# Graph attention on eight cores: x and the first weights on two DMA queues, the other q and k weights in two parts, and a new layout of slots

## The chip, the cores and the metric

One Trainium2 chip, all 8 cores, each with 2 of the 16 samples and its own copy of the weights. The cores don't talk to each other. The time is device microseconds of the slowest core. TensorE is called PE, VectorE DVE, ScalarE ACT, GpSimd POOL and SyncE SP below, as in the profile.

## What is computed

```python
h = relu(layernorm(x))                       # x: (16, 512, 512) f32, no weights in the norm
q, k, v = h @ Wq.T, h @ Wk.T, h @ Wv.T       # split into 16 heads of 32
a = q @ k.T * 512 ** -0.5 + (adj + adj)      # adj: (16, 512, 512), the same for all heads
p = softmax(where(row of a is not all 0, a, -inf)), 0 where that is nan
x + (p @ v, heads put together) @ Wo.T
```

## The kernel before

Everything is f32; where a product needs more precision than one pass of the rounded type gives, each operand is split into a rounded part (hi) and the rest (lo), and three products are made: hi by hi, lo by hi, hi by lo. A projection of 128 x 512 outputs is so 12 matmuls (4 blocks of the contraction, 3 parts) of 512 columns each; the text calls one of them a product. ACT makes the rounded part (`round_w`, `round_hT`, ...), DVE or POOL the rest (`split_w`, `split_hT`, ...).

The attention of a core is 128 units of (sample, chunk of 4 heads, 128-row tile, head), in this order; a chunk is 16 units, n = 0 to 7 counts them over both samples. For unit g PE makes the scores (L625), DVE adds adj and takes the row maximum in one instruction (L786), ACT takes the exponential and its sum (L949). The first 8 units of a chunk are turned by DVE in 32 x 32 blocks (`turn_blocks`, L798) and put in place by 12 DMAs (`exchange`, L431) and 4 POOL copies; the other 8 are transposed by PE (L633) and copied by DVE or ACT (L803, L955). Then PE weighs v with them (L671), and what comes out is scaled, split and multiplied by Wo (`o_rows`, L600), and the residual is added by DVE (L839). q and k of a chunk are split by POOL and laid out as a stack by 12 DMAs (`fill_stack`, L444).

Engines run their own instruction streams in order and wait for each other by semaphores. Their order is written out as slots: in slot s each engine does its part of unit s or of one some slots back, and what else the plans at the top of the file put there. `QK_PLAN[(sample, chunk)]` holds for q and for k the first slot, how many of the 12 products go in it and in each slot after it, the slot of ACT's copy and that of POOL's split. `V_PLAN` (first slot, counts, copy) and `O_PLAN` (first slot, counts, DVE's addition) are alike, `BLOCK_LAGS` says how many slots behind a unit its turn comes, and `COPIES_BY_VECTOR` which PE-transposed units of a chunk DVE copies. PE makes the scores of unit s + 2 at the head of slot s, three banks in a ring, so it starts at slot -3.

Ahead of the slots is the start. x of sample 0 comes in four tiles of 128 rows (`load_x`, L396); DVE takes statistics (`row_stats`, L733 to L737), POOL the inverse deviation, DVE normalises (L742), PE transposes (L612, `transpose_h`), ACT writes hT_hi with the relu (L917), DVE hT_lo (L750). DVE does tiles in the order stats 0, stats 1, normalise 0, stats 2, normalise 1, stats 3, normalise 2, split 0, normalise 3, split 1 to 3. PE fills the time with products that nobody reads (`unused_products`, L680): 11 and 1 ahead of transpose 0, 7 ahead of transpose 1, 7 after it. Then it makes q and k of chunk 0 (`first_qk`, L542), in 12 groups of 4 matmuls of 256 columns, by half of hT and by part, with the transposes of tiles 2 and 3 between the first of them, then v of tiles 0 and 1 (`v_rows`, L576), and enters slot -3. The other q and k products are L528.

All DMAs are issued by SP, each about 0.4 to 0.6 us of SP's time, on one queue that the 16 DMA engines serve: x 0, x 1, first q weights (chunk 0, `load_qk`, L405), x 2, x 3, first k weights; then, after a wait for x 2, both halves of Wv (L409), q's other three chunks in one, adj 0 (L402); after the transposes x 1 of sample 1, k's other three chunks, the stack of chunk 0, adj 1, and so on down the list in the diff. ACT rounds q's and k's other chunks ahead of slot 0 in one instruction of 1536 elements each; DVE splits q's, POOL k's.

The first weights of q and k are staged in `swapped`, which exchange 0 writes later, and so waits for their splits. `staged` gives the place; `weights_ready` is PE's wait for them.

Of the kernel before, what the change touches and what calls it, by code (L numbers as in the profile page):

```python
# [1182 lines left out]
```

## Time and profile before

| | us |
|---|---|
| median of 2 runs (216.14 to 216.28) | 216.21 |
| profiled execution, all told | 216.71 |
| its span, slowest core (core 3) | 214.8 |
| spans of the eight cores | 211.0 to 214.8 |
| PE busy in the span of core 3 | 201.5 (94%) |
| DVE busy | 171.2 (80%) |
| ACT busy | 150.4 (70%) |
| POOL busy | 104.1 (48%) |

A profile is of one execution; its span runs from the first to the last instruction of a core, and the rest of its time lies around it. Matmuls are pipelined, so a busy PE isn't PE at its peak. "Idle before, releaser" is the time that an engine stood still ahead of an instruction and what ended that. The granted clock is TensorE's, as a share of 2.4 GHz.

### The profile page before, as it was taken

What the parts mean: (1) busy time and instruction counts of PE and PEld (TensorE: products, weight loads), DVE (VectorE), ACT (ScalarE), POOL (GpSimd) and SP (SyncE); (2) the same over time, 40 slices, a digit from 0 to 9 for tenths busy, and PEclk for the clock granted to TensorE, in tenths of its full rate; (3) what the DMA queues carried; (4) which work ended last, traced back from release to release, by engine and by line L of the source; (5) the groups of instructions that cost most, each with busy time, mean ns of one, the idle gap of its engine ahead of it and who ended that gap; (6) DMA issues with size and microseconds to landing.
All of it is one profiled execution on the core that took longest, in us unless ns stands there. A gap on an engine that the chain in (4) does not pass through costs nothing.

```text
span 214.8 us, 4643 instructions; the slowest of 8 cores (211.0 to 214.8 us)
## 1 busy us (share of the span) xinstructions
PE 201.5 (94%) x1464; PEld 156.7 (73%) x1464; DVE 171.2 (80%) x423; ACT 150.4 (70%) x357; POOL 104.1 (48%) x139
## 2 busy tenths in 40 slices
PE   7599989999999999999999999999999979979994
PEld 7499668888866887688778867786677546647773
DVE  2473815999999879998998699889999997993163
ACT  2234744658796989688767997897887699676530
POOL 1270061558710892099179537952793183058200
PEclk9969999999999999999999999999999999997999
DMA  5589488278882587687859886999686987029615
GB/s 116 177 232 352 111 189 278 88 173 209 205 208 67 120 193 181 148 185 181 211 140 215 196 199 224 209 240 232 147 195 182 214 201 176 0 60 210 180 55 187
DMA packets 18504, 38.06 MB, mean 177 GB/s; under 512 B 3760, under 2 KB 4016, under 8 KB 18480
## 3 DMA queue, kind: packets, MB, share of 16 engines
q1 hardware_dynamic: 18480, 37.76, 69.7%
q8 instruction: 12, 0.20, 0.4%
q14 instruction: 12, 0.10, 0.2%
HBM read 10.49 MB, written 2.10 MB: 59 GB/s over the span
## 4 chain that ended last, share of the span: by engine, by line
PE 78%; DVE 8%; DMA 5%; SPq 4%; issue 3%; ACT 1%; DVEq 0%
PE proj_ps L528 18%; PE s_ps L625 13%; PE o_ps L671 12%; PE t_ps L633 12%; PE proj_ps L576 8%; PE proj_ps L600 5%; DMA rows<-in_x 3%; SPq L431 3%; PE s_ps L542 3%; DVE ring L786 2%; DVE turned L798 2%; PE s_ps L600 2%; DMA swapped<-turned 2%; PE t_ps L643 2%; PE o_ps L680 1%
## 5 line engine op out<-in xcount | busy, mean ns | idle before, releaser
L949 ACT ACTIVATE ring<-ring,neg_max 128x512 f32<-128x512 f32 x128 | 92.2, 721 | 25.6 <-DVE neg_max L786 25.2
L786 DVE CUSTOM_DVE_ANT_0 ring<-s_ps,adj_sb 128x512 f32<-128x512 f32 x128 | 83.8, 675 | 13.9 <-PE s_ps L625 13.6
L625 PE MATMUL s_ps<-qk_stack 96*128 96x512 f32 x128 | 54.5, 449 | 2.9 <-DVE neg_max L786 2.5
L798 DVE STREAM_TRANSPOSE turned<-ring 128x512 f32<-128x512 f32 x64 | 42.5, 693 | 1.4 <-DMA swapped<-turned 1.4
L633 PE MATMUL t_ps<-ident,ring 128*128 128x128 f32 x256 | 39.2, 276 | 1.8 <-ACT pT L955 1.6
L633 PEld LDWEIGHTS t_ps<-ident,ring 128*128 128x128 f32 x256 | 31.1, 141 | 10.7 <-ACT ring L949 2.9
L1089 POOL COPY swapped<-turned 32x1024 f32<-32x1024 f32 x32 | 33.1, 1035 | 3.5 <-POOL qk_parts L1104 0.8
L625 PEld LDWEIGHTS s_ps<-qk_stack 96*128 96x128 f32 x128 | 23.7, 190 | 11.2 <-DVE neg_max L786 6.3
L955 ACT ACTIVATE pT<-t_ps 128x512 f32<-128x512 f32 x38 | 22.4, 589 | 6.0 <-PE t_ps L633 5.8
L949 ACT ACTIVATION_READ_ACCUMULATOR ring<-ring,neg_max 128x1 f32 x128 | 24.4, 191 | 0.0
L803 DVE COPY pT<-t_ps 128x512 f32<-128x512 f32 x26 | 17.9, 689 | 7.6 <-PE t_ps L633 7.2
L1064 POOL TENSOR_TENSOR wq_lo<-oT,wq_hi 128x512 fp32r<-128x512 f32 x3 | 3.8, 1278 | 19.8 <-ACT wq_hi L974 19.8
L1056 POOL TENSOR_TENSOR r_row<-r_small 128x512 f32<-128x512 f32 (+2 forms) x10 | 8.8, 876 | 9.4 <-DVE r_small L814 5.1
L1018 POOL TENSOR_TENSOR rstd<-var_eps,norm_power 128x1 f32<-128x1 f32 x8 | 5.3, 664 | 12.7 <-DVE var_eps L737 12.6
L1111 POOL CAST qk_parts<-k_raw 128x512 fp32r<-128x512 f32 x7 | 4.3, 610 | 13.9 <-DMA qk_stack<-qk_parts 13.5
L733 DVE BATCH_NORM_STATS2 stats<-rows 128x6 f32<-128x512 f32 x8 | 5.5, 689 | 6.6 <-DMA rows<-in_x 6.6
L786 DVE DVE_READ_ACCUMULATOR2_ANT neg_max<- 128x1 f32 x128 | 10.6, 83 | 0.0
L680 PE MATMUL o_ps<-ident 128*128 128x128 f32 x52 | 9.2, 352 | 1.5 <-POOL ident L1117 1.5
L576 PE MATMUL proj_ps<-wv_lo,hT_hi 128*128 128x512 f32 x32 | 9.9, 396 | 0.4 <-DVE wv_lo L762 0.4
L1064 POOL TENSOR_TENSOR oT_lo<-oT,oT_hi 128x512 fp32r<-128x512 f32 x4 | 5.2, 1295 | 9.6 <-ACT oT_hi L974 9.6
L680 PEld LDWEIGHTS o_ps<-ident 128*128 128x128 f32 x52 | 8.7, 262 | 1.5 <-POOL ident L1117 1.5
L528 PE MATMUL proj_ps<-hT_hi,wq_hi 128*128 128x512 f32 x28 | 9.0, 402 | 0.9 <-ACT v_first L944 0.9
(110 smaller groups left out, 370.8 us busy)
## 6 DMA issues: line engine op xcount, KB each, us to landing
qk_stack<-qk_parts SPq DMA_DIRECT2D x96, 128.0 KB, 2.4
swapped<-turned SPq DMA_DIRECT2D x96, 128.0 KB, 2.3
rows<-in_x SPq DMA_DIRECT2D x8, 256.0 KB, 4.9
adj_sb<-in_adj SPq DMA_DIRECT2D x8, 256.0 KB, 4.3
v_first<-in_x SPq DMA_DIRECT2D x8, 256.0 KB, 3.3
out<-v_first SPq DMA_DIRECT2D x7, 256.0 KB, 2.5
turned<-in_wv SPq DMA_DIRECT2D x2, 512.0 KB, 6.4
wo_stage<-in_wo SPq DMA_DIRECT2D x4, 256.0 KB, 4.6
```

Source lines behind the costliest of these rows:

```text
L528: mm = nc.tensor.matmul(out_ps, lhs[part == 1](k), rhs[part == 2](k), start=(i == 0), stop=(i == STEPS - 1))
L576: mm = nc.tensor.matmul(proj_bank("v", s, nt), operands[0][part == 1](k), operands[1][part == 2](k), start=(i == 0), stop=(i == STEPS - 1))
L625: nc.tensor.matmul(s_ps[:, g % (AHEAD + 1), :], stack[:, 0, j, nt * P:(nt + 1) * P], stack[:, 1, j, :], start=True, stop=True).then_inc(sc ...
L633: mm = nc.tensor.transpose(t_bank("p", g)[:, m * P:(m + 1) * P], ring[:, g % RING, m * P:(m + 1) * P], ident[:, :])
L671: mm = nc.tensor.matmul(o_ps[j * HD:(j + 1) * HD, first * P:end * P], v_sb[s][:, m, h * HD:(h + 1) * HD], moving, start=(m == 0), stop=(m ...
L680: nc.tensor.matmul(o_ps[:, 0:P], ident[:, :], ident[:, :], start=True, stop=True)
L786: nc.vector.tensor_tensor_reduce(ring[:, g % RING, :], s_ps[:, g % (AHEAD + 1), :], adj_sb[:, nt, :], -2.0, 3e38, ALU.add, ALU.min, neg_ma ...
L798: nc.vector.transpose(turned_by_unit[:, u], ring[:, g % RING, :]).then_inc(blocks_T, 1)
L803: nc.vector.tensor_copy(pT_of(g), t_bank("p", g)).then_inc(pT_copied, 1)
L949: nc.scalar.activation(ring[:, g % RING, :], ring[:, g % RING, :], ACT.Exp, bias=neg_max[:, g % UNITS:g % UNITS + 1], scale=-1.0, accum_ou ...
L955: nc.scalar.activation(pT_of(g), t_bank("p", g), ACT.Copy).then_inc(pT_copied_act, 1)
L1089: nc.gpsimd.tensor_copy(by_quad[1][quad, r], by_quad[0][quad, r]).then_inc(kept, 1)
```

## The change

x's four tiles are loaded first on SP's queue; ACT issues the loads of the first q and k weights on its own. SP waits for x 0 instead of x 2 ahead of Wv. q's and k's other chunks come as chunk 1 (ahead of the slots) and chunks 2 and 3 (behind the stack of chunk 0), and are rounded and split in two parts, the second ones by ACT and POOL in slots 2 and 3. The twelve first groups of q and k have another order. DVE normalises x tile 3 ahead of all splits of hT, and POOL waits for all four normalised tiles before it splits weights. PE waits for weights at chunk 2 too. The plans of slots and SP's list are new. The diff, cut:

```diff
-BLOCK_LAGS = (4, 3, 3, 3, 2, 2, 1, 1)
-
-COPIES_BY_VECTOR = ((2, 3), (1, 2, 6), (0, 1, 2, 4, 6, 7), (0, 1, 2, 4), (1, 2, 4), (1, 2, 4, 5), (0, 2))
-LAST_COPIES_BY_VECTOR = (2, 3, 4, 11, 14)
-
-
-QK_PLAN = {(0, 1): ((-2, (11, 0, 1), 1, 1), (0, (2, 2, 8), 3, 8)),
-           (0, 2): ((7, (3, 8, 1), 10, 10), (6, (6, 6), 8, 18)),
-           (0, 3): ((9, (1, 5, 5, 0, 1), 14, 24), (13, (2, 0, 10), 16, 26)),
-           (1, 0): ((23, (2, 5, 1, 0, 4), 28, 36), (29, (3, 0, 5, 1, 3), 34, 35)),
-           (1, 1): ((39, (1, 6, 1, 0, 0, 0, 4), 46, 56), (46, (1, 6, 3, 0, 2), 51, 51)),
-           (1, 2): ((60, (2, 6, 4), 63, 68), (62, (3, 0, 6, 2, 1), 67, 73)),
-           (1, 3): ((67, (1, 1, 0, 0, 10), 72, 89), (71, (1, 0, 1, 7, 0, 0, 0, 0, 3), 80, 98))}
+BLOCK_LAGS = (4, 3, 2, 2, 2, 2, 1, 1)
+
+COPIES_BY_VECTOR = ((2,), (1, 2, 4, 6), (1, 2, 4, 6, 7), (0, 1, 2, 4), (1, 2, 4), (2, 4, 5), (0, 2))
+LAST_COPIES_BY_VECTOR = (1, 2, 3, 5, 7, 9, 12, 13, 14, 15)
+
+
+QK_PLAN = {(0, 1): ((-2, (6, 4, 2), 1, 1), (2, (12,), 3, 3)),
+           (0, 2): ((6, (4, 7, 1), 9, 9), (3, (4, 6, 0, 2), 7, 17)),
+           (0, 3): ((8, (3, 2, 5, 0, 1, 1), 14, 24), (13, (3, 2, 7), 16, 23)),
+           (1, 0): ((34, (5, 2, 0, 1, 4), 39, 39), (27, (1, 0, 3, 1, 0, 5, 0, 2), 35, 35)),
+           (1, 1): ((40, (5, 1, 1, 0, 2, 3), 46, 54), (47, (2, 4, 0, 5, 0, 1), 53, 53)),
+           (1, 2): ((58, (1, 0, 0, 9, 2), 63, 68), (62, (2, 1, 4, 1, 2, 1, 1), 69, 69)),
+           (1, 3): ((68, (1, 0, 7, 4), 72, 92), (71, (1, 0, 0, 7, 0, 0, 0, 0, 4), 80, 88))}
 
 V_PLAN = {(0, 1): (-3, (8,), 0),
-          (0, 2): (-3, (6, 6), 0),
-          (0, 3): (2, (1, 3, 6, 1, 1), 7),
-          (1, 0): (22, (10, 2), 24),
-          (1, 1): (34, (8, 1, 0, 0, 3), 39),
-          (1, 2): (50, (1, 2, 5, 3, 0, 0, 1), 57),
-          (1, 3): (56, (6, 5, 0, 0, 1), 61)}
...
-O_PLAN = {(0, 0): (79, (2, 4, 1, 2, 0, 0, 0, 0, 3), 88),
-          (0, 1): (87, (1, 9, 0, 1, 1), 92),
-          (0, 2): (91, (2, 0, 3, 1, 1, 1, 0, 4), 99),
-          (0, 3): (98, (1, 7, 1, 0, 0, 1, 1, 0, 0, 0, 0, 0, 1), 111)}
-
...
-NORM_PLAN = ((8, 14), (9, 16), (12, 18), (13, 20))
-
-HT_PLAN = ((16, 16, 18), (18, 18, 20), (18, 20, 22), (22, 22, 23))
+          (0, 2): (-3, (1, 11), 0),
+          (0, 3): (0, (2, 0, 10), 3),
+          (1, 0): (22, (8, 4), 24),
+          (1, 1): (23, (4, 5, 0, 0, 3), 28),
+          (1, 2): (52, (4, 5, 0, 0, 3), 57),
+          (1, 3): (56, (2, 4, 6), 59)}
+
+O_PLAN = {(0, 0): (80, (5, 0, 4, 0, 0, 0, 0, 2, 1), 89),
+          (0, 1): (88, (4, 7, 0, 1), 92),
+          (0, 2): (91, (2, 0, 1, 2, 0, 3, 0, 0, 3, 0, 1), 102),
+          (0, 3): (101, (6, 0, 1, 3, 1, 0, 0, 0, 0, 1), 111)}
+
+LAST_O_PLAN = {0: (111, 118, 125, 132),
+               1: (119, 120, 120, 132),
+               2: (125, 126, 127, 139),
+               3: (125, 133, 140, 141),
+               4: (126, 128, 141, 146)}
+
+NORM_PLAN = ((5, 13), (6, 17), (9, 18), (13, 18))
+
+HT_PLAN = ((16, 16, 18), (18, 18, 21), (18, 21, 22), (22, 22, 23))
...
+W_PARTS = ((1, 2), (2, 4))
+W_REST_AT = {'q': 2, 'k': 3}
...
+LAST_PART = {"q": 1, "k": 1}
...
-            def load_qk(k, w, first, last, done):
-                sp.dma_start(staged(k, first, last), w[:, first:last]).then_inc(done, 16)
+            def load_qk(k, w, part):
+                chunks = W_PARTS[part]
+                sp.dma_start(staged(k, *chunks), w[:, slice(*chunks)]).then_inc(w_in[k][part], 16)
...
-            load_x(0, 0)
-            load_x(0, 1)
-            load_qk("q", wq, 0, 1, w_first_in["q"])
-            load_x(0, 2)
-            load_x(0, 3)
-            load_qk("k", wk, 0, 1, w_first_in["k"])
-
-            sp.wait_ge(x_in[2], 16)
+            for nt in range(NT):
+                load_x(0, nt)
+
+            sp.wait_ge(x_in[0], 16)
             load_v(0)
             load_v(1)
-            load_qk("q", wq, 1, CHUNKS, w_in["q"])
+            load_qk("q", wq, 0)
             load_adj(0, 0)
+            load_qk("k", wk, 0)
+            fill_stack(0, 0)
+            load_qk("q", wq, 1)
+            load_qk("k", wk, 1)
+            load_adj(0, 1)
             sp.wait_ge(hT_made, NT)
             load_x(1, 1)
-            load_qk("k", wk, 1, CHUNKS, w_in["k"])
-            fill_stack(0, 0)
-            load_adj(0, 1)
-            load_x(1, 2)
-            load_adj(0, 3)
             load_x(1, 0)
             load_adj(0, 2)
             load_wo(0)
             load_x(1, 3)
+            load_adj(0, 3)
+            load_x(1, 2)
             fill_stack(0, 1)
             exchange(0)
             fill_stack(0, 2)
+            load_wo(1)
             exchange(1)
-            load_wo(1)
             fill_stack(0, 3)
             exchange(2)
             fill_stack(1, 0)
...
             load_adj(1, 2)
             load_residual(0, 0)
             load_adj(1, 3)
+            load_wo(3)
             load_wo(2)
-            load_wo(3)
             exchange(4)
+            fill_stack(1, 2)
+            load_residual(0, 3)
             load_residual(0, 1)
             load_residual(0, 2)
-            load_residual(0, 3)
-            fill_stack(1, 2)
             exchange(5)
+            store(0, 0)
             store(0, 1)
-            store(0, 0)
             fill_stack(1, 3)
+            exchange(6)
             store(0, 2)
-            exchange(6)
+            load_residual(1, 1)
+            store(0, 3)
+            load_residual(1, 3)
             load_residual(1, 2)
+            load_residual(1, 0)
             exchange(7)
-            store(0, 3)
-            load_residual(1, 0)
-            load_residual(1, 3)
-            load_residual(1, 1)
...
-                done = (w_first_hi, w_first_lo) if chunk == 0 else (w_hi_done, w_lo_done)
-                pe.wait_ge(done[part][which], 1)
+                if chunk == 0:
+                    pe.wait_ge((w_first_hi, w_first_lo)[part][which], 1)
+                else:
+                    pe.wait_ge((w_hi_done, w_lo_done)[part][which], min(chunk, 2))
...
-                                          stop=(half == 1 and part == 2 and k == KT - 1))
-                if half == 1 and part == 2:
+                                          stop=((half, part, k) == (1, LAST_PART[which], KT - 1)))
+                if (half, part) == (1, LAST_PART[which]):
...
-                    if s == 0 and c == 1:
+                    if s == 0 and c in (1, 2):
...
             first_qk("q", 0, 0)
             transpose_h(0, 2)
             first_qk("k", 0, 0)
-            transpose_h(0, NT - 1)
+            transpose_h(0, 3)
             first_qk("q", 0, 2)
+            first_qk("k", 0, 2)
+            first_qk("q", 1, 0)
+            first_qk("k", 1, 0)
             first_qk("q", 0, 1)
-            first_qk("q", 1, 0)
-            first_qk("k", 0, 2)
-            first_qk("k", 1, 0)
+            first_qk("q", 1, 2)
             first_qk("q", 1, 1)
-            first_qk("q", 1, 2)
+            first_qk("k", 1, 2)
             first_qk("k", 0, 1)
             first_qk("k", 1, 1)
-            first_qk("k", 1, 2)
...
             normalise(0, 2)
-            split_hT(0, 0)
             normalise(0, 3)
-            split_hT(0, 1)
-            split_hT(0, 2)
-            split_hT(0, 3)
+            for nt in range(NT):
+                split_hT(0, nt)
             split_first_q()
             split_first_k()
             split_wv(0)
             split_wv(1)
-            split_w("q")
+            split_w("q", 0)
...
+            def load_first_qk(k, w):
+                act.dma_start(staged(k, 0, 1), w[:, 0:1]).then_inc(w_first_in[k], 16)
...
+            load_first_qk("q", wq)
+            load_first_qk("k", wk)
...
-            round_w("q")
+            round_w("q", 0)
             copy_v(0, 0)
-            round_w("k")
+            round_w("k", 0)
...
+                for k, at in W_REST_AT.items():
+                    if slot == at:
+                        round_w(k, 1)
...
+            pool.wait_ge(h_done, NT)
             split_first_w("q")
             split_first_w("k")
-            split_w("k")
+            split_w("k", 0)
             for slot in range(SLOTS + CU + PER):
+                for k, at in W_REST_AT.items():
+                    if slot == at:
+                        split_w(k, 1)
```

## Rows read from the trace of the kernel before

**Rows 1.** Cores: span and mean granted clock of each.

```profile
core 0: 213.7 us, clock 0.992
...
core 3: 214.8 us, clock 0.984
...
core 5: 214.7 us, clock 0.992
```

**Rows 2.** Windows of core 3, busy us (and instructions) by engine.

```profile
core 3: us, PE busy (x) PEld busy (x) DVE busy (x) ACT busy (x) POOL busy (x), PEclk, DMA share, GB/s
...
12.00:16.00 4.00, 4.00 (x25) 4.00 (x25) 2.73 (x4) 1.03 (x3) 3.27 (x3) 0.64 0.89 266
...
24.00:28.00 4.00, 3.62 (x16) 2.69 (x16) 2.61 (x2) 2.25 (x3) 0.18 (x1) 1.00 0.87 202
28.00:32.00 4.00, 3.14 (x15) 2.24 (x14) 0.70 (x2) 1.79 (x4) 3.31 (x1) 1.00 0.82 191
...
40.00:60.00 20.00, 20.00 (x109) 16.71 (x107) 19.65 (x53) 14.45 (x36) 13.17 (x18) 1.00 0.75 174
...
140.00:160.00 20.00, 18.98 (x148) 13.93 (x146) 19.54 (x49) 16.80 (x43) 12.31 (x16) 1.00 0.88 203
```

**Rows 3.** Timeline of core 3, the start: start, length, what, idle before it.

```profile
5.83 0.54 DVE L742 TENSOR_SCALAR rows<-rows,mean_var,rstd 128x512 f32<-128x512 f32 x1
...
9.20 0.69 DVE L733 BATCH_NORM_STATS2 stats<-rows 128x6 f32<-128x512 f32 x1 [2.83 <-DMA rows<-in_x]
...
10.81 0.66 PE L612 MATMUL proj_ps<-ident,rows 128*128 128x128 f32 x4 [2.16 <-DVE rows L742]
...
11.30 3.03 PE L680 MATMUL o_ps<-ident 128*128 128x128 f32 x14
...
12.73 1.41 DVE L742 TENSOR_SCALAR rows<-rows,mean_var,rstd 128x512 f32<-128x512 f32 x1
```

**Rows 4.** Timelines of core 0 (first two lines) and core 1 (third), the start.

```profile
7.39 0.69 DVE L733 BATCH_NORM_STATS2 stats<-rows 128x6 f32<-128x512 f32 x1 [1.16 <-DMA rows<-in_x]
...
9.50 1.73 PE L680 MATMUL o_ps<-ident 128*128 128x128 f32 x14
...
10.41 0.69 DVE L733 BATCH_NORM_STATS2 stats<-rows 128x6 f32<-128x512 f32 x1 [4.43 <-DMA rows<-in_x]
```

**Rows 5.** DMA of core 3, 0 to 12 us, 40 slices: busy tenths, GB/s.

```profile
DMA  0000000069999990038865698999764300001967
GB/s 0 0 0 0 0 0 0 27 273 403 362 382 280 259 48 0 20 14 164 89 82 89 171 287 273 355 396 362 294 260 171 143 27 14 0 0 27 96 150 150
```

**Rows 6.** Core 3, products round scores 0 and 1: chain (two), then timeline.

```profile
25.00 3.92 PE proj_ps L576 x16
...
36.32 1.83 PE proj_ps L528 x8
...
31.40 1.21 PE L528 MATMUL proj_ps<-hT_hi,wq_hi 128*128 128x512 f32 x4 [0.86 <-ACT v_first L944]
```

**Rows 7.** Window of core 3 from unit 1 to unit 15, columns of rows 2.

```profile
34.50:55.50 21.00, 21.00 (x101) 17.33 (x100) 20.38 (x53) 15.13 (x37) 12.88 (x16) 1.00 0.72 193
```

**Rows 8.** Exchange 4's landings and the next turn: cores 0, 0, 3, 3.

```profile
DMA to landing us min/median/max: 3.5/3.8/6.5
...
142.64 1.30 DVE L798 STREAM_TRANSPOSE turned<-ring 128x512 f32<-128x512 f32 x2 [2.34 <-ACT ring L949]
...
DMA to landing us min/median/max: 3.5/3.6/4.5
...
143.70 1.30 DVE L798 STREAM_TRANSPOSE turned<-ring 128x512 f32<-128x512 f32 x2 [0.18 <-DMA swapped<-turned]
```

**Rows 9.** SP's issues of a stack in core 3; the page's unit and turn groups.

```profile
22.77 7.67 SPq L444 DMA_DIRECT2D qk_stack<-qk_parts  x12
...
L786 DVE CUSTOM_DVE_ANT_0 ring<-s_ps,adj_sb 128x512 f32<-128x512 f32 x128 | 83.8, 675 | 13.9 <-PE s_ps L625 13.6
...
L798 DVE STREAM_TRANSPOSE turned<-ring 128x512 f32<-128x512 f32 x64 | 42.5, 693 | 1.4 <-DMA swapped<-turned 1.4
```

More of the change, by code:

```diff
@@ L73 @@
+O_PLAN = {(0, 0): (80, (5, 0, 4, 0, 0, 0, 0, 2, 1), 89),
[3 rows of a table added]
+LAST_O_PLAN = {0: (111, 118, 125, 132),
[5 more added lines that the diff above has]
+HT_PLAN = ((16, 16, 18), (18, 18, 21), (18, 21, 22), (22, 22, 23))
 WEIGH_BLOCKS_AT, WEIGH_AT, WEIGH_LAST_AT = 14, 6, 6
 WEIGH_LAST_BLOCKS_AT = 9
-FINISH_AT = {'invert': 3, 'spread': 6, 'copy': 6, 'normalise': 8, 'round': 8}
@@ L77 @@
-FINISH_LAST_AT = {'invert': 4, 'spread': 6, 'copy': 7, 'normalise': 7, 'round': 8, 'split': 9}
-FINISH_LAST_BLOCKS_AT = {'invert': 1, 'spread': 6, 'copy': 7, 'normalise': 10, 'round': 10, 'split': 12}
-ROUND_WO_AT = (63, 67, 76, 85)
+FINISH_AT = {'invert': 3, 'spread': 6, 'copy': 7, 'normalise': 8, 'round': 8}
+FINISH_LAST_AT = {'invert': 3, 'spread': 6, 'copy': 7, 'normalise': 7, 'round': 7, 'split': 10}
+FINISH_LAST_BLOCKS_AT = {'invert': 1, 'spread': 6, 'copy': 7, 'normalise': 10, 'round': 10, 'split': 11}
@@ L174, in graph_attention @@
         w_first_in = {k: sem(f"w{k}_first_in") for k in "qk"}
-        w_in = {k: sem(f"w{k}_in") for k in "qk"}
+        w_in = {k: [sem(f"w{k}_in{part}") for part in range(2)] for k in "qk"}
         wv_in = [sem(f"wv_in{half}") for half in range(2)]
@@ L423, in exchange @@
                         sp.wait_ge(w_first_lo[k], 1)
-                        sp.wait_ge(w_lo_done[k], 1)
+                        sp.wait_ge(w_lo_done[k], 2)
                 else:
@@ L751, in split_hT, with split_w @@
                                                in1=f(hT_hi[:, :, cols]), op0=ALU.max, op1=ALU.subtract).then_inc(hT_lo_done, 1)
-            def split_w(k):
-                dve.wait_ge(w_hi_done[k], 1)
-                nc.vector.tensor_tensor(w_lo[k][:, 1:], staged(k, 1, CHUNKS), f(w_hi[k][:, 1:]), ALU.subtract).then_inc(w_lo_done[k], 1)
+            def split_w(k, part):
+                chunks = W_PARTS[part]
+                dve.wait_ge(w_hi_done[k], part + 1)
+                nc.vector.tensor_tensor(w_lo[k][:, slice(*chunks)], staged(k, *chunks), f(w_hi[k][:, slice(*chunks)]),
+                                        ALU.subtract).then_inc(w_lo_done[k], 1)
             def split_wv(half):
@@ L891, in round_first_w, with round_w @@
                 nc.scalar.activation(w_hi[k][:, 0:1], staged(k, 0, 1), ACT.Copy).then_inc(w_first_hi[k], 1)
-            def round_w(k):
-                act.wait_ge(w_in[k], 16)
-                nc.scalar.activation(w_hi[k][:, 1:], staged(k, 1, CHUNKS), ACT.Copy).then_inc(w_hi_done[k], 1)
+            def round_w(k, part):
+                chunks = W_PARTS[part]
+                act.wait_ge(w_in[k][part], 16)
+                nc.scalar.activation(w_hi[k][:, slice(*chunks)], staged(k, *chunks), ACT.Copy).then_inc(w_hi_done[k], 1)
             def round_wv(half):
@@ L1023, in split_first_w, with split_w @@
                                         ALU.subtract).then_inc(w_first_lo[k], 1)
-            def split_w(k):
-                pool.wait_ge(w_hi_done[k], 1)
-                nc.gpsimd.tensor_tensor(w_lo[k][:, 1:], staged(k, 1, CHUNKS), f(w_hi[k][:, 1:]),
+            def split_w(k, part):
+                chunks = W_PARTS[part]
+                pool.wait_ge(w_hi_done[k], part + 1)
+                nc.gpsimd.tensor_tensor(w_lo[k][:, slice(*chunks)], staged(k, *chunks), f(w_hi[k][:, slice(*chunks)]),
                                         ALU.subtract).then_inc(w_lo_done[k], 1)
@@ L1072, in keep_diagonal @@
                         pool.wait_ge(w_first_lo[k], 1)
-                        pool.wait_ge(w_lo_done[k], 1)
+                        pool.wait_ge(w_lo_done[k], 2)
                 else:
```

6 lines of the change are left out of this document (1 added, 5 removed).

## The prediction

> **What bounds the kernel now.** Read the cores first [rows 1]: the time is that of the slowest core, and 0, 3 and 5 lie within 1.2 us of each other (213.7 to 214.8), so a gain on one core alone is worth little. The windows of core 3 come next [rows 2]: TensorE (PE) is busy all of 40 to 60 us and 18.98 of 20 us at 140 to 160, where VectorE (DVE) is busy 19.54. So PE sets the pace in the middle, both engines do late, and PE is idle only at the start: 24 to 32 us hold 1.24 us of idle (4.00 - 3.62 and 4.00 - 3.14). A later start of PE is kept to the end. So I read the start line by line.
>
> On core 3 DVE waits 2.83 us for the third x tile, until 9.20. Because DVE takes the statistics of tile 2 before it normalises tile 1, the transpose of tile 1 starts only at 10.81, after 2.16 us of idle PE; the 14 unused products behind it then take 3.03 us [rows 3], against 1.73 us on core 0 [rows 4]. The granted clock in 12 to 16 us is 0.64 of full [rows 2]: part of that stretch ran at 1.2 instead of 2.4 GHz, after an idle PE. That costs core 3 about 3.03 - 1.73 = 1.3 us. On core 0 tile 2 came at 7.39, on core 1 at 10.41 [rows 4]. In what the DMA moved on core 3 [rows 5], 40 slices of 0.3 us, x tiles 0 and 1 pass at 259 to 403 GB/s until 4.2 us; then eight slices hold 0 to 164 GB/s, some with idle DMA engines (digits 0): that is the first q weights' turn, and x tiles 2 and 3 stand behind it in one queue. After it they and the k weights pass, and the queue runs dry near 9.6 us. Part (a) of the change is about this stall.
>
> **The change part by part.** The profiled execution took 216.71 us for a span of 214.8 (1.9 outside it). The runs' median, 216.21, is 0.5 lower. I sum in the span of core 3 and then take off 214.8 and add 216.2.
>
> (a) *x alone on SyncE's queue, first q and k weights on ScalarE's.* ScalarE has nothing to do then, so its two issues cost nothing. No row shows two queues at work, so bounds: if the weights took nothing from x, tile 2 would be there when DVE gets to it, and the 2.83 us of idle DVE go [rows 3]. If x tile 2 lands behind the k weights as well, it is later by their data time: 256 KB at the 143 to 294 GB/s of the last full slices [rows 5], say 220, is 1.2 us. The idle DMA engines after 4.2 us say that there is room for x while the weights are slow; but both queues end in the same DMA engines. No row is nearer to one end, so I take the middle, (-2.8 + 1.2)/2: **-0.8**, tile 2 at 8.4 on core 3. By the same rule core 1 (4.43 us of idle) gains 1.6 and core 0 (1.16 us) nothing [rows 4].
>
> (b) *DVE normalises tile 3 before it splits hT, and POOL waits for h_done before it splits weights.* The normalise took 1.41 us beside POOL's subtraction where that of tile 0 took 0.54 [rows 3]; it also moves ahead of one split. Most is slack: PE has products in between. The order of the first products keeps q complete at the ninth group of 12 and k at the twelfth. I take **-0.2** (bounds 0 and 0.54 - 1.41 = -0.9).
>
> (c) *Slots of the start.* Before: 14 v products between slot -3's start and score 0, 17 more before score 1. After: 9 and 17. A product costs 3.92/16 = 0.245 or 1.83/8 = 0.23 us [rows 6]. Score 0 so comes 5 x 0.23 = 1.15 us earlier, but the products are only moved. What goes is a wait: q (0,1) waited 0.86 us for a bank that ScalarE copies only after the first exponential [rows 6]; that copy now comes 1.15 us earlier while PE has as many products in front (20 = 14 + 6 before, 9 + 11 after). So -0.86. ScalarE's rounding of one chunk instead of three is off the path too (ScalarE waits more than it works there), and the remaining rounds in slots 2 and 3 meet a ScalarE busy 1.79 of 4 us at 28 to 32 [rows 2]; POOL's two splits in slots 2 and 3 are needed only by chunk 2. Given back: from unit 1 to unit 15 DVE was busy 20.38 of 21.00 us [rows 7], so a hole in its work there isn't made good. The new plan puts 12 k and 10 v products into slot 2: 22 x 0.23 = 5.1 us of PE between scores 4 and 5, with units 2, 3, 4 and three turns, 3 x 0.68 + 3 x 0.69 = 4.1 us, for DVE [rows 9]. DVE has started 1.15 us earlier for unit 0 and 1.15 + 0.86 for unit 1, which covers the hole of 1.0, but not where a load is late as well. Sum of (c): **-0.5** (bounds -0.9 and +2).
>
> (d) *SyncE's order round exchange 4.* Now three residual loads (768 KB) are issued right behind exchange 4; its slowest transfer on core 0 lands 6.5 us after its issue, where the median is 3.8, and DVE sits idle 2.34 us before the turn of chunk 5; on core 3 the slowest is 4.5 us and the idle is 0.18 [rows 8]. The new order puts the 12 stack transfers of (1,2) between, which are issued one per 0.6 us, so the loads start 7 us later (7.67 us for such a dozen [rows 9]). Gain on core 3 **-0.2**, on core 0 up to -2.3. That is why core 0 has room. Exchange 7 now follows the residual loads of sample 1 instead of preceding them; those wait for stores that are out long before it, so I take 0 (a late one would delay the last chunk by what it lacks).
>
> (e) *The other slots.* The sum of the products is the same. DVE makes one copy fewer (0.6 us) in chunk 5, inside 140 to 160 us where it is busy 19.54 of 20 [rows 2]; ScalarE has the room (16.80). Three copies more in the last chunk fall where DVE has nothing else. I take **-0.3** (bounds -1 and +1; each slot can hit a late releaser).
>
> Sum on core 3: -0.8 - 0.2 - 0.5 - 0.2 - 0.3 = -2.0, so 216.2 - 2.0 = **214.2 us**. Cores 0, 1 and 5 come out lower by the same sums (core 0: -0.2 - 0.5 - 2.3 - 0.3 = -3.3 from 213.7), so core 3 stays the slowest.
>
> **The rivals.** *x runs free.* The weights do not hold x at all, or come late because ScalarE's table load is placed ahead of their issues. For it: the idle DMA engines [rows 5]. Against it: they all share 16 engines. Then tile 2 brings 2.8 on core 3 instead of 0.8, PE's idle before 10.8 us goes and with it the 1.3 us at the low clock; the first k weights, which the queue delivers up to 9.6 us now, then limit and take back some 0.9. 214.2 - 2.0 - 1.3 + 0.9 = **211.8**.
>
> *The two queues take turns, and x waits (slower).* Place: the rings of the 16 DMA engines from 2 to 10 us. x tile 0 is interleaved with q, tile 1 with k, so tile 1 comes when 1 MB has landed instead of 0.5 MB, and tile 2 behind all the weights. Normalising tile 1 is then 1.2 us later than now, and PE is idle from 6 to 12 us, so that the low clock covers the first products too: they and the transposes take some 7 us at full clock, and if half of that runs at half speed it adds about 1.7 beyond the 1.3 of now. 216.2 + 1.2 + 1.7 - 1.2 for (b) to (e) = **217.9**. It decides as soon as tile 1 lands behind tile 2's present time. For it: the 256 KB of q filled some 2.4 us of slow slices on core 3 [rows 5], and nothing in the code gives x priority. Against it: total bytes are the same.
>
> The Trainium skill (DMA: Bandwidth & Descriptors, section "Queues, rings and completion order") says that each DMA engine goes round-robin between queue rows, packet by packet, which is this rival's mechanism; the same page ("Issuing engines are not separate DMA queues") has it that a second issuing engine saves only issue time. No row of this trace has a second queue of loads, so it can't be checked before the change runs.
>
> *DVE starves in slots 2 to 8.* The 22 products leave a hole of 5.1 - 4.1 = 1.0 us, and unit 4 may wait for adj (0,1): its load is issued after 12 stack transfers (7.67 us of issuing [rows 9]) and now behind another 1 MB of weights, 3 us of data at the 350 GB/s of good slices [rows 5], of which the earlier start of DVE makes another 1.2 short. Of these I count 1.0 + 1.2 = 2.2 us given back: 214.2 + 2.2 = **216.4**. Against it: PE needs no score from unit 4 until its 22 products are through.
>
> **How the numbers follow.** Chances: forecast 0.45, x free 0.27, queues take turns 0.18, DVE starves 0.10. Faster by over 2% (under 211.9, about what a measurement of this kernel can tell from no change) is a bit over half of x free (0.14) and a little of the forecast (0.03): 0.17. Slower by over 2% (above 220.5) is only the tail of the turns: 0.03. Within 2%: 0.80. The range for 8 in 10 reaches down to 0.8 below x free and up to the turns: 211.0 to 217.8.
>
> **What would show it.** Right: x tile 2's statistics near 8.4 us on core 3 and earlier than now on cores 1 and 5; the normalise of tile 3 at 0.54 us; no wait at the first q (0,1) product; score 0 about 1.2 us sooner after the first products; the slowest transfer of exchange 4 under 4.5 us on all cores. Wrong: statistics of tile 1 after 7 us (turns); a mean clock that falls; DVE idle before unit 4 or 5 for over 1 us with PE waiting for neg_max afterwards (starves); a new wait before chunk 7's weighing.

## The result and the profile after

| | before | after |
|---|---|---|
| median of the runs, us | 216.37 (10 runs) | 224.76 (11 runs, 222.11 to 226.3) |
| profiled execution | 216.71 | 223.77 |
| spans of the eight cores | 211.0 to 214.8 | 212.9 to 222.0 |

The ratio is 1.034, 95% interval 1.030 to 1.039: slower by 3.4%, where 214.2 and at most 217.8 were forecast. In many executions of e5 to e12, and of before beside them, cores 0 to 3 ran at a lower clock, so there I give the slowest of cores 4 to 7 (the median over the runs) beside that of before. Cores of after first, beside [rows 1]:

```profile
core 0: 219.5 us, clock 0.983
core 1: 221.3 us, clock 0.969
core 2: 212.9 us, clock 0.992
core 3: 222.0 us, clock 0.977
core 4: 215.6 us, clock 0.991
core 5: 222.0 us, clock 0.969
core 6: 214.8 us, clock 0.990
core 7: 222.0 us, clock 0.975
```

Three cores (2, 4 and 6) are 1.4 to 3.3 us above where they were, five are 5.8 to 11.0 us above it, at a lower mean clock. Keep the three in mind. Then the start of core 3, where [rows 3] stood:

```profile
0.72 0.41 ACTq L896 DMA_DIRECT2D swapped<-in_wq  x1
1.16 0.46 ACTq L896 DMA_DIRECT2D swapped<-in_wk  x1
...
7.92 0.69 DVE L739 BATCH_NORM_STATS2 stats<-rows 128x6 f32<-128x512 f32 x1 [7.92 <-DMA rows<-in_x]
...
10.57 1.11 PE L618 MATMUL proj_ps<-ident,rows 128*128 128x128 f32 x4 [3.57 <-DVE rows L748]
...
11.48 2.94 PE L686 MATMUL o_ps<-ident 128*128 128x128 f32 x14
...
13.88 0.55 DVE L748 TENSOR_SCALAR rows<-rows,mean_var,rstd 128x512 f32<-128x512 f32 x1 [0.44 <-POOL rstd L1033]
```

x tile 0 is the first load on its queue, and still its statistics start only at 7.92 us (6.1 to 7.9 on the eight cores, before 3.3 to 3.8). Two weight loads were issued on the other queue at 0.72 and 1.16; e4 below shows that they are the cause. PE stands still for 3.57 us, and the 14 unused products take 2.94 us as in [rows 3]. The DMA view of the same 12 us, beside [rows 5], with its two queues (packets, MB, share of the window's 16 engines) and the time from issue to landing of ACT's two loads:

```profile
DMA  0000000979859996099734799977753366497934
GB/s 0 0 0 0 0 34 0 102 266 375 184 198 157 150 144 55 7 130 198 164 150 164 259 321 362 362 280 273 287 219 130 130 137 75 41 137 150 205 55 68
...
q1 hardware_dynamic: 629, 1.27, 45.7%
q10 hardware_dynamic: 288, 0.52, 23.8%
...
swapped<-in_wq ACTq DMA_DIRECT2D x1, 256.0 KB, 7.4
swapped<-in_wk ACTq DMA_DIRECT2D x1, 256.0 KB, 8.1
```

From 3 to 6.6 us (twelve slices) the engines' digits are 5 to 9 in all but three, and they move 7 to 198 GB/s, where x alone moved 259 to 403 in [rows 5]. x 0 and x 1, issued at 0.73 and 1.18, took 7.2 and 7.8 us: x 0 and the q weights landed within 0.2 us of each other, and x 1 and the k weights within 0.4. The start doesn't hold the main loss, though: unit 0 comes at 29.94 us, 0.63 later than before (29.31), since part (c) makes five products fewer ahead of it. From unit 0 to unit 16 core 3 takes 32.48 us instead of 26.21, **6.3 more**. Windows of that stretch, beside [rows 7] and [rows 2]:

```profile
core 3: us, PE busy (x) PEld busy (x) DVE busy (x) ACT busy (x) POOL busy (x), PEclk, DMA share, GB/s
34.50:55.50 21.00, 17.22 (x63) 13.58 (x62) 12.82 (x34) 10.89 (x24) 10.62 (x10) 0.84 0.77 217
...
40.00:44.00 4.00, 1.72 (x8) 1.09 (x6) 2.56 (x6) 3.90 (x8) 3.34 (x2) 1.00 1.03 367
44.00:48.00 4.00, 2.50 (x6) 2.05 (x7) 2.10 (x6) 0.82 (x2) 3.69 (x4) 0.59 0.33 124
48.00:52.00 4.00, 4.00 (x11) 3.10 (x11) 3.15 (x9) 0.98 (x3) 0.55 (x1) 0.55 0.75 175
...
140.00:160.00 20.00, 19.13 (x147) 13.88 (x146) 17.23 (x44) 17.09 (x43) 9.38 (x12) 1.00 0.95 219
```

PE was busy all 21 us of [rows 7], at clock 1.00; now it is idle 3.8 us of them, and the two windows from 44 to 52 us, of which the first holds the last 1.5 us of the idle, stand at 0.59 and 0.55, that is mostly at 1.2 GHz. Late in the kernel (140 to 160) nothing is worse. What PE waited for, from the timeline:

```profile
32.24 0.58 SPq L411 DMA_DIRECT2D swapped<-in_wq  x1
32.86 0.45 SPq L411 DMA_DIRECT2D swapped<-in_wk  x1
...
39.52 1.06 ACT L905 ACTIVATE wq_hi<-swapped 128x1024 fp32r<-128x1024 f32 x1 [2.65 <-DMA swapped<-in_wq]
40.66 2.38 POOL L1043 TENSOR_TENSOR wq_lo<-swapped,wq_hi 128x1024 fp32r<-128x1024 f32 x1 [2.45 <-ACT wq_hi L905]
...
43.00 2.35 POOL L1043 TENSOR_TENSOR wk_lo<-swapped,wk_hi 128x1024 fp32r<-128x1024 f32 x1
...
45.50 2.05 PE L532 MATMUL proj_ps<-hT_hi,wk_hi 128*128 128x512 f32 x4 [3.78 <-POOL wk_lo L1043]
```

Read it upwards from the last line. The first k product of chunk 2 stands 3.78 us idle for POOL's wk_lo. It doesn't read wk_lo: `qk` waits for both parts of the weights ahead of a chunk's first product, though the first four are hi by hi, and wk_hi was rounded by 42.24 us. No run moved that wait, so what it costs isn't known. POOL made wq_lo and wk_lo one behind the other, 2.38 and 2.35 us; it could begin only when ACT had rounded; ACT had waited 2.65 us for a load that SP issued at 32.24, behind the twelve stack transfers of (0,0) (24.53 to 32.2). Now the three good cores: this wait is 1.70, 1.37 and 1.35 us on cores 2, 4 and 6, and 3.33 to 4.86 on the others. Core 2's line and both cores' windows of 40 to 52 us:

```profile
41.82 1.16 PE L532 MATMUL proj_ps<-hT_hi,wk_hi 128*128 128x512 f32 x4 [1.70 <-POOL wk_lo L1043]
```

```profile
core 2: us, PE busy (x) PEld busy (x) DVE busy (x) ACT busy (x) POOL busy (x), PEclk, DMA share, GB/s
40.00:52.00 12.00, 10.30 (x48) 8.34 (x47) 10.91 (x30) 7.62 (x19) 7.68 (x8) 1.00 0.72 193
...
core 3: us, PE busy (x) PEld busy (x) DVE busy (x) ACT busy (x) POOL busy (x), PEclk, DMA share, GB/s
40.00:52.00 12.00, 8.22 (x24) 6.24 (x23) 7.81 (x20) 5.70 (x13) 7.58 (x6) 0.72 0.70 222
```

One program, one execution: with 1.70 us of waiting PE keeps its full clock and makes 48 matmuls, with 3.78 it has 0.72 of it and makes 24. Over the eight cores, unit 0 to unit 16 takes 27.6 us on the mean of the three and 32.3 on that of the five: 4.7 more, for a wait 2.6 us longer (4.03 against 1.47).

A second load was late in the same stretch: DVE waited for adj (0,1) ahead of unit 4, 4.48 us on core 3 until 41.44, and 1.73 to 6.78 us on the eight cores. On the five cores that wait ended 2.8 to 4.1 us before PE's for wk_lo. On the other three it was 1.7 to 2.8 us, and the sixteen units took 27.5 to 27.8 us, where they take 27.5 in e1, which has no such wait. So PE was held by wk_lo, as the timelines have it; no run takes away one of these two waits and leaves the other.

### The profile page after: what moved, and what is told of

Read it like the earlier page. It is cut to its first block, busy times and chain, and to the rows that moved or that the text cites. A ratio compares the mean times of both kernels' runs of the same rounds, so it can differ in the third digit from the quotient of the medians.

```text
span 222.0 us, 4651 instructions; the slowest of 8 cores (212.9 to 222.0 us)
## 1 busy us (share of the span) xinstructions
PE 204.1 (92%) x1464; PEld 157.9 (71%) x1464; DVE 169.6 (76%) x424; ACT 149.6 (67%) x358; POOL 106.2 (48%) x141
## 4 chain that ended last, share of the span: by engine, by line
PE 57%; DMA 13%; SPq 12%; DVE 9%; issue 4%; POOL 2%; ACT 1%; DVEq 0%; POOLq 0%
PE proj_ps L532 13%; PE o_ps L677 10%; PE s_ps L631 9%; SPq L437 9%; PE t_ps L639 8%; DMA swapped<-turned 6%; PE proj_ps L582 5%; DVE turned L806 4%; DMA rows<-in_x 4%; SPq L450 3%; DMA swapped<-in_wq 3%; DVE ring L794 3%; PE proj_ps L606 3%; PE s_ps L548 3%; PE o_ps L686 2%
## 5 line engine op out<-in xcount | busy, mean ns | idle before, releaser
L631 PE MATMUL s_ps<-qk_stack 96*128 96x512 f32 x128 | 53.7, 447 | 1.5 <-DVE neg_max L794 1.2
L639 PEld LDWEIGHTS t_ps<-ident,ring 128*128 128x128 f32 x256 | 30.6, 140 | 11.4 <-ACT ring L959 3.3
L811 DVE COPY pT<-t_ps 128x512 f32<-128x512 f32 x27 | 18.6, 690 | 9.9 <-PE t_ps L639 9.6
L965 ACT ACTIVATE pT<-t_ps 128x512 f32<-128x512 f32 x37 | 21.6, 584 | 0.3
L686 PE MATMUL o_ps<-ident 128*128 128x128 f32 x52 | 10.6, 390 | 1.5 <-POOL ident L1133 1.5
L532 PE MATMUL proj_ps<-hT_hi,wk_hi 128*128 128x512 f32 x28 | 8.8, 400 | 3.3 <-POOL wk_lo L1043 3.3
L927 ACT ACTIVATE hT_hi<-proj_ps 128x512 fp32r<-128x512 f32 x6 | 3.6, 604 | 11.7 <-PE proj_ps L618 11.6
L686 PEld LDWEIGHTS o_ps<-ident 128*128 128x128 f32 x52 | 10.4, 306 | 1.5 <-POOL ident L1133 1.5
L582 PE MATMUL proj_ps<-wv_hi,hT_hi 128*128 128x512 f32 x32 | 9.7, 398 | 0.0
```

The costliest lines, as they stand in the source:

```text
L532: mm = nc.tensor.matmul(out_ps, lhs[part == 1](k), rhs[part == 2](k), start=(i == 0), stop=(i == STEPS - 1))
L582: mm = nc.tensor.matmul(proj_bank("v", s, nt), operands[0][part == 1](k), operands[1][part == 2](k), start=(i == 0), stop=(i == STEPS - 1))
L631: nc.tensor.matmul(s_ps[:, g % (AHEAD + 1), :], stack[:, 0, j, nt * P:(nt + 1) * P], stack[:, 1, j, :], start=True, stop=True).then_inc(sc ...
L639: mm = nc.tensor.transpose(t_bank("p", g)[:, m * P:(m + 1) * P], ring[:, g % RING, m * P:(m + 1) * P], ident[:, :])
L686: nc.tensor.matmul(o_ps[:, 0:P], ident[:, :], ident[:, :], start=True, stop=True)
L965: nc.scalar.activation(pT_of(g), t_bank("p", g), ACT.Copy).then_inc(pT_copied_act, 1)
```

## The experiments

The theory: two losses that are independent of each other, the late rest weights (**late weights**) and the first weights' load beside x's (**second queue**). The rival to the first was part (c)'s hole in DVE's work (the 22 products of slot 2), the rival to the second the new order of the first products.

**e1: after, with chunks 2 and 3 of q and k loaded ahead of the stack.**

```diff
             load_qk("k", wk, 0)
-            fill_stack(0, 0)
             load_qk("q", wq, 1)
             load_qk("k", wk, 1)
+            fill_stack(0, 0)
```

> Changed kernel with one edit: the loads of q's and k's chunks 2 and 3 stand ahead of the 12 transfers of the first stack instead of behind them. Theory (late weights): in the changed kernel ScalarE waits for them until 39.5 us on core 3, GpSimd's two splits end at 45.35 and TensorE stands still 3.8 us in slot 3, then loses more to a low clock and an emptied pipeline; unit 16 is 6.9 us later than before although unit 0 is only 0.6 later. So with the loads early: no wait of TensorE on wk_lo above 1 us, unit 16 back by 4 to 6 us, time 218 to 221 against 224.8. Rival (late adj 1 and the batch of 22 products in slot 2 are what stops the pipeline, DVE waited 4.5 us for adj): the wait on wk_lo goes but the time stays at 223 or above.

**e2: after, with the first weights on SP's queue between the x tiles, as before. e3: both edits.**

```diff
...
-            for nt in range(NT):
-                load_x(0, nt)
-
-            sp.wait_ge(x_in[0], 16)
+            load_x(0, 0)
+            load_x(0, 1)
+            load_first_qk("q", wq)
+            load_x(0, 2)
+            load_x(0, 3)
+            load_first_qk("k", wk)
+
+            sp.wait_ge(x_in[2], 16)
...
-            load_first_qk("q", wq)
-            load_first_qk("k", wk)
             round_hT(0, 0)
```

> Changed kernel with one edit: the first q and k weights go back to SyncE's queue between x tiles 1 and 2 and behind tile 3, with the wait for tile 2 ahead of Wv, as in the kernel before. Theory (two queues take turns): x tile 0 lands at 3.4 to 3.9 us again instead of 6.1 to 7.9, unit 0 starts 2 to 3 us sooner on every core, but the late weights of slot 3 stay: time 221 to 223.5. Rival (TensorE waits for the weights of chunk 2 whatever the start does, since their loads stand behind the stack): the whole gain is there only if those loads move with the start; if they are held by other things, time within 1 us of 224.8.

> Changed kernel with both edits of the other two runs: first weights on SyncE's queue, chunks 2 and 3 loaded ahead of the stack. Theory: both mechanisms add up, and what is left is the new layout of slots, worth -1 to +1 against the kernel before: 215 to 217.5. Rival (the new slots themselves are slower, whatever the loads do): 219 or more.

| | median | ratio to before (interval) | unit 0 at | PE's wait for wk_lo |
|---|---|---|---|---|
| after | 224.76 | 1.034 (1.030 to 1.039) | 28.4 to 31.2 | 1.35 to 4.86 |
| e1 | 220.26 | 1.015 (1.007 to 1.024) | 29.8 to 31.8 | 1.33 to 1.35 |
| e2 | 220.35 | 1.012 (1.007 to 1.017) | 24.9 to 28.9 | 1.35 to 4.47 |
| e3 | 216.15 | 0.993 (0.989 to 0.997) | 24.9 to 28.2 | 1.34 to 1.36 |

The late weights cost 1.034 - 1.015 = 1.9% (4 us), the second queue 1.034 - 1.012 = 2.2% (5 us), each known to about 1% by the intervals; taken from e3's side (1.012 - 0.993, 1.015 - 0.993) they are the same. Without both the rest of the change is worth 0.7%. e1's wait of 1.3 us is more than the 1 us expected, and e2 is a little faster than expected. e2 repeats the picture of the two kinds of core within one execution. Its cores 1, 3, 4, 6 waited 1.35 to 1.69 us for wk_lo and had spans of 210.3 to 213.3; cores 0, 2, 5, 7 waited 3.73 to 4.47 and had 216.1 to 218.3. Two neighbours of each kind from the view of cores:

```profile
core 2: 218.3 us, clock 0.984
core 3: 210.3 us, clock 1.000
...
core 6: 210.3 us, clock 1.000
core 7: 217.8 us, clock 0.984
```

Means of the four and the four, us:

| e2 | cores 1, 3, 4, 6 | cores 0, 2, 5, 7 |
|---|---|---|
| wait for wk_lo | 1.5 | 4.0 |
| unit 0 at | 25.0 | 27.0 |
| unit 0 to unit 16 | 27.7 | 32.3 |
| unit 16 to the end | 158.9 | 158.1 |
| span | 211.5 | 217.4 |

Of the 5.8 us between the spans 2.0 are there at unit 0, ahead of the wait. The stretch with the wait is 4.6 us longer, for a wait 2.5 us longer. The clock accounts for the 2.1 us that are left: from the end of the wait to 52 us it was 0.74 to 0.77 on the four late cores, 1.7 to 2.6 us of full-clock time (10.02 x 0.24 = 2.4 on core 0), and 1.00 on the other four over 36 to 52 us.

**e4: before, with only the first weights' loads moved to ACT's queue (x's four tiles first on SP's).** Nothing else of the change is in it.

```diff
-            load_x(0, 0)
-            load_x(0, 1)
-            load_qk("q", wq, 0, 1, w_first_in["q"])
-            load_x(0, 2)
-            load_x(0, 3)
-            load_qk("k", wk, 0, 1, w_first_in["k"])
+            for nt in range(NT):
+                load_x(0, nt)
...
+            load_first_qk("q", wq)
+            load_first_qk("k", wk)
             round_hT(0, 0)
```

> Kernel before with one edit: the first q and k weights are loaded on ScalarE's queue, the four x tiles alone on SyncE's. Theory (two queues take turns): x tiles 0 and 1 land 2.5 to 4 us later, tile 2 between nothing and 2 us later, unit 0 comes 1 to 3 us later on all cores; the kernel has no late weights in slot 3, so this is the whole cost: 217.5 to 219. Rival (the queues are no cost by themselves, since total bytes are the same): within 0.7 us of 216.3.

222.53 (4 runs), ratio 1.021 (1.010 to 1.031), above the 217.5 to 219 expected. Timeline and windows of its core 3:

```profile
7.34 0.69 DVE L729 BATCH_NORM_STATS2 stats<-rows 128x6 f32<-128x512 f32 x1 [7.34 <-DMA rows<-in_x]
```

```profile
8.00:12.00 4.00, 1.98 (x9) 1.98 (x10) 3.79 (x12) 0.82 (x2) 2.13 (x3) 0.58 0.46 130
12.00:16.00 4.00, 4.00 (x22) 4.00 (x22) 3.10 (x7) 1.28 (x3) 2.01 (x2) 0.57 0.98 338
```

Tile 0 is late in the old order of products too, PE is idle half of 8 to 12 us, and the clock is 0.58 and 0.57 in windows of which the second was 0.64 in [rows 2]. Unit 0 came at 29.7 to 32.1 us instead of 26.1 to 29.3, 3.4 us later on the mean of the cores. The second queue alone costs what after minus e2 says, within the intervals; where the microsecond beyond unit 0's delay goes wasn't looked for.

**e5: e3, with the rest weights rounded and split in slot 1. e6: e5 with x's tiles first and the first weights behind them, all on SP's queue, and e9 is e6 run again beside e10 to e12.**

```diff
-W_REST_AT = {'q': 2, 'k': 3}
+W_REST_AT = {'q': 1, 'k': 1}
```

> The kernel of run e3_both (first weights on SyncE, chunks 2 and 3 loaded ahead of the stack), and ScalarE rounds and GpSimd splits those chunks in slot 1 instead of slots 2 and 3. In e3_both GpSimd's two splits of 2.4 us each still end 1.34 us after TensorE wants chunk 2's k weights in slot 3. Theory (what is left of the stall is GpSimd's start, since ScalarE and the loads are there by then): the wait of 1.34 us on wk_lo goes, unit 16 comes 1 to 1.5 us sooner than in e3_both against unit 0, time 0.990 to 0.998 of e3_both, so 0.983 to 0.991 of before. Rival (DVE is the one that is late by then: from unit 4 to 16 it has as much work as time): the wait goes but unit 16 stays within 0.4 us.

> The kernel of run e5_rest_rounds_early, and SyncE issues all four x tiles ahead of the first q and k weights, all on one queue. It gives x the place that the change meant to give it, without a second queue. Theory (what is ahead in the queue decides): statistics of tile 2 at 6.2 to 6.5 us on every core instead of 7.4 to 9.9, the first product of q is then limited by q's weights, near 10 to 11 us, and unit 0 comes at 24 to 25.5 on all cores: slowest core 1 to 3 us better than e5. Rival (the weights are what is slow, and they now come later by the time of two x tiles): tile 2 is early but the first products of q and k start no sooner than in e5, no gain or a loss up to 1 us.

> The kernel of run e6_x_first once more, since its executions and those of the kernel before beside them all had one die at a lower clock. Theory: statistics of tile 2 at 6.0 to 6.8 us and unit 0 at 24.3 to 26.0 on every core; the start is worth 2.5 to 3.5 us on the cores that were late before, the later slots 1 to 2, and units 4 to 16 cost 1 more: time 0.980 to 0.988 of before, 212 to 214. Rival (the slowest core is set late in the program by waits that the start does not touch): 0.990 or more.

In e5 the wait of 1.34 us is gone, but on cores 4 to 7 the sixteen units take 27.1 us against e3's 27.5, and the slowest of these cores is at 213.95 where before has 213.8: the gain of 0.9% to 1.7% that was expected can't be seen, and the rival's 0.4 us fits. Even without the long wait (e1, e3, e5 on cores 4 to 7) the sixteen units take 27.1 to 27.5 us, where they take 26.1 to 26.4 on all cores of before; what costs this microsecond in the new slots stays open. In e6 and e9 tile 2's statistics start at 6.0 to 7.2 us and unit 0 at 24.2 to 26.2; the slowest of cores 4 to 7 is at 211.7 and 211.6 (medians of 9 and 9 runs) where before has 213.8 and 214.0: 1% faster, short of the 1.2% to 2% expected of e9. All told the medians are 217.63 against 220.69, and 216.31 against 218.04.

**e11: before, with x's tiles ahead of the first q and k weights, on one queue.** Its first five loads are in the order x 0 to x 3, q, k; nothing else is changed.

> Kernel before with one edit: SyncE issues the four x tiles ahead of the first q and k weights, one queue. Theory (x tile 2's place in the queue holds the start, the weights have slack): tile 2 at 6.0 to 6.8 us, unit 0 at 25.5 to 27 us on all cores against 26.2 to 29.3, time 0.988 to 0.995 of before. Rival (the gain in e6 came from DVE's and GpSimd's new order, not from x): unit 0 spread from 26 to 29 as before, time within 0.4%.

Tile 2 at 6.1 to 7.0 us, unit 0 at 25.15 to 27.0 on all cores, time 0.995 (0.990 to 1.000) of before, the slowest of cores 4 to 7 at 213.7 against 214.0: half a per cent at most. So the stall of [rows 3] and [rows 4] was real, and an order of issue removes it; alone it is worth little.

**e8: after, with ACT waiting for x tile 1 before it issues the weights. e12: that, with e1's and e5's edits, and SP waiting for the first k weights before it loads Wv.** The first edit below is in both, the second in e12 alone.

```diff
+            act.wait_ge(x_in[1], 16)
             load_first_qk("q", wq)
...
-            sp.wait_ge(x_in[0], 16)
+            sp.wait_ge(w_first_in["k"], 16)
             load_v(0)
```

> Changed kernel with one edit: ScalarE waits until x tile 1 is there before it issues the loads of the first q and k weights on its queue. Theory (two queues take turns only while both hold work): x tiles 0 and 1 land at 3.4 to 4.9 us as in the kernel before, tile 2 by 6.5; q's weights land near 8 and k's near 9.5; unit 0 at 26 to 28 instead of 28.4 to 31.2; the late weights of slot 3 stay, so the time is 220.5 to 223 against 224.8. Rival (the second queue is itself slow, whatever stands on the first): the weights come so late that unit 0 is no sooner than in the changed kernel.

> Changed kernel with chunks 2 and 3 loaded ahead of the stack and rounded in slot 1 (as e5), the first weights on ScalarE's queue after x tile 1 has landed (as e8), and SyncE waits for the first k weights before it issues Wv, so that the second queue never shares with a long load. In e8 the q weights issued at 4.1 us landed at 14.3 while Wv and more went out on SyncE's queue. Theory (turns between the two queues made them late, not the second queue itself): q's weights land by 8.5 and k's by 10 us, unit 0 at 24.5 to 26.5, and Wv, issued near 10, is late by at most 1 us for its rounding: time within 1% of e9. Rival (the second queue is slow by itself): q's weights still land after 11 us.

e8 took 226.39 (slowest of cores 4 to 7: 221.1, before beside it 213.8). Half of the theory held: tile 0's statistics at 3.3 to 4.2 us, tile 2's at 6.3 to 6.9. The other half missed: unit 0 came at 29.2 to 32.5 us, not at 26 to 28, and the time was expected at 220.5 to 223. Core 5's timeline, and the time from issue to landing of its two first weight loads:

```profile
3.62 0.81 SPq L415 DMA_DIRECT2D turned<-in_wv  x2
...
4.12 0.38 ACTq L896 DMA_DIRECT2D swapped<-in_wq  x1
...
14.27 0.63 ACT L900 ACTIVATE wq_hi<-swapped 128x512 fp32r<-128x512 f32 x1 [6.59 <-DMA swapped<-in_wq]
```

```profile
DMA to landing us min/median/max: 10.1/10.6/11.1
```

This time the weights were the load that came second, beside x 2 and x 3, 1 MB of Wv and what SP issued behind it, and they took 10 us (8.1 to 11.1 on the eight cores). In e12 only x 2 and x 3 were still on their way beside them; core 5 again:

```profile
8.79 0.63 ACT L900 ACTIVATE wq_hi<-swapped 128x512 fp32r<-128x512 f32 x1 [0.42 <-DMA swapped<-in_wq]
...
16.23 1.06 ACT L910 ACTIVATE wv_hi<-turned 128x1024 fp32r<-128x1024 f32 x1 [2.47 <-DMA turned<-in_wv]
```

```profile
DMA to landing us min/median/max: 4.6/4.7/4.8
```

The same loads on the same queue now take 4.7 us (3.1 to 6.3 on the eight cores), and all of them have landed by 10.8 us, not after 11 as the rival had it. But Wv is issued late (10.74 us on core 0), ACT waits 2.5 us for it on core 5, and unit 0 comes at 24.5 to 33.3. The time is 221.8 (4 runs, before 218.04), the slowest of cores 4 to 7 is at 213.65 (before 214.0), so what e12 costs isn't settled. The queue of ACT isn't slow by itself; in e8 it was the loads beside it that made the weights late.

**e10: e9, with slot 2's 22 products spread over slots 0 to 3.**

```diff
-QK_PLAN = {(0, 1): ((-2, (6, 4, 2), 1, 1), (2, (12,), 3, 3)),
+QK_PLAN = {(0, 1): ((-2, (6, 4, 2), 1, 1), (1, (2, 6, 4), 3, 3)),
...
-          (0, 3): (0, (2, 0, 10), 3),
+          (0, 3): (0, (4, 2, 6), 3),
```

> The kernel of run e9_x_first_again with the 22 products of slot 2 spread: k of chunk 1 as 2, 6, 4 over slots 1 to 3, v of tile 3 as 4, 2, 6 over slots 0 to 2. In e6, units 4 to 16 take 20.1 us against 19.0 in the kernel before, with no wait for weights left. Theory (DVE starves in that batch and cannot make it good, my fourth case): units 4 to 16 take 19 to 19.6 us, time 0.5 to 1 us under e9. Rival (what is lost there is TensorE's and DVE's sum of work over units 4 to 16, which the order does not change, since unit 4 itself comes no later): units 4 to 16 longer or shorter only by as much as unit 4 moves, unit 16 within 0.3 us of e9.

0.995 (0.990 to 0.999) of before, with the slowest of cores 4 to 7 at 213.25 where e9 beside it has 211.6. Units 4 to 16 take 19.4 us instead of 20.2, as the theory had it, but units 0 to 4 take 9.1 instead of 7.0, so the sixteen take 28.45 us on core 5 against 27.13 in e9: PE waits for banks that ACT has yet to copy, 1.2 us for v's where e9 waits 0.9 and, in this line,

```profile
32.18 0.73 PE L537 MATMUL proj_ps<-hT_hi,wk_hi 128*128 128x512 f32 x2 [0.78 <-ACT q_raw L945]
```

This spread is worse than the lump; whether another one is better wasn't tried.

**e7: before, with the stack of (1,2) ahead of the residual loads (part (d) alone).**

```diff
             exchange(4)
+            fill_stack(1, 2)
             load_residual(0, 1)
             load_residual(0, 2)
             load_residual(0, 3)
-            fill_stack(1, 2)
```

> Kernel before with one edit: the 12 stack transfers of (1,2) are issued ahead of the three residual loads behind exchange 4. My prediction's part (d) said that these loads delay exchange 4's last transfers: then its slowest transfer lands in under 4.5 us on all cores and units 80 to 88 take 11.2 to 11.6 us on all cores (before: up to 13.65), time 0.99 to 1.0. Rival (the landing depends on how the cores of a pair share memory then, not on these loads): the landing stays 4 to 6 us on half the cores and units 80 to 88 spread as before; time within 0.5% of before.

221.1 against 220.69. On cores 4 to 7 exchange 4's slowest transfer took 3.8, 4.9, 5.5 and 5.5 us, before 5.8, 5.3, 3.9 and 4.8: some down, some up, no trend; the slowest of these cores 214.15 against 213.8.

## Why the prediction was wrong, step by step

*What bounds the kernel.* Right in the main: in before, unit 0 comes 2.8 us later on cores 1, 3, 5 and 6 than on the other four, and their spans are 2.2 us longer on the mean. The stall of tile 2 was real (e11), but taking it away alone gave half a per cent at most.

*(a), taken as -0.8, bounds -2.8 and +1.2.* Failed, and outside its bounds: the second queue costs 4.4 to 5 us (e4 2.1%, after minus e2 2.2%). Of the rivals the one that came true is **the two queues take turns**, to which I gave 0.18: statistics of tile 1 after 7 us (7.6 to 9.6), PE idle for 3.0 to 5.1 of the 6 us from 6 to 12, and a clock under 1.00 from 8 to 16 us on all cores. Its mechanism was right, and so was its pairing: x 0 came with q and x 1 with k. Its price, +1.2 + 1.7, was too small. The +1.2 was the delay of tile 1 by the weights' data time at 220 GB/s, the rate of the last full slices in [rows 5]; the shared slices moved 7 to 198, tile 0 was late by 2.3 to 4.5 us, and tile 1 by 3.1 to 5.3. The unweighted middle between the bounds had no ground but that no row was nearer to either.

The Trainium skill (DMA: Bandwidth & Descriptors, "Queues, rings and completion order") has the engines go round-robin between queue rows. The traces agree with it: on core 3 tile 0 at 7.92 instead of 3.81 us with 512 KB of weights beside it, x 0 and q landing 0.2 us apart, and on core 5 in e8 a median of 10.6 us for each 256 KB beside Wv, against 4.7 without it in e12. The chance ought to have leaned on that rule.

*(b), -0.2.* Right in kind: the normalise of tile 3 takes 0.55 us, and from the first product to unit 0 there are 13.78 us in e3's core 0 against 15.15 before, 1.15 of that by the five products moved; 0.2 are left for (b).

*(c), -0.5.* The 0.86 us wait did go. What failed is one sentence: "POOL's two splits in slots 2 and 3 are needed only by chunk 2". That is true, and chunk 2's k products begin in **slot 3** of the very plan that I read for its counts. The chain load, round, split q, split k, product was never summed: from the issue at 32.24 to 45.35, 13.1 us, where slots 0 to 3 leave less. It costs 1.9% (e1); in e2's late cores nearly half of what the stretch loses (2.1 of 4.6 us) is by the clock. The bound of +2 was for another hole, and no rival held this one. Under (c) I also wrote that "ScalarE's rounding" was off the path, by ACT's load; what counted was not how busy ACT was but when its input came.

*DVE starves (0.10).* Its hole wasn't what cost: e10 spread the products and lost time. Its late adj did come, on all eight cores, by 1.73 to 6.78 us of idle DVE before unit 4, but not its price: PE was held by wk_lo, until after unit 4 was done on DVE. In e1 that load of adj comes behind the stack alone, and no idle DVE before unit 4 ends with it.

*(d), -0.2 and up to -2.3 on core 0.* Not borne out. e7 moves it alone and gains nothing, and in after the slowest transfers of exchange 4 are 4.3 to 7.1 us on the eight cores (before 3.9 to 6.5). One profile's 6.5 us on one core was no trend.

*(e), -0.3.* Right in sign, too small: from unit 16 to 127 core 3 took 141.56 us instead of 142.28, -0.7, and the mean of the eight cores went from 141.9 to 140.5. Behind unit 127 core 3 took 18.02 instead of 17.0 (e3 18.1; means of the cores 17.9 and 17.5); why wasn't tried and stays open. I had counted DVE's added copies in the last chunk as three, where the plan has five more there (10 for 5).

Core 3 adds up: +0.6 to unit 0, +6.3 to unit 16, -0.7 to unit 127, +1.0 behind it, 7.2 of 222.0 - 214.8.
